# One query-weight load in place of two, and eight token tiles per blend in place of one

**Trace summary.** One profiled execution on the slowest core, in us unless ns is written; L12 is line 12 of the kernel. 1 busy time (PEld: TensorE's weight loads), 2 busy tenths in 40 slices (PEclk: granted clock), 3 DMA queues, 4 the chain that ended last, 5 costly groups with the idle time before them and its releaser, 6 DMA issues.

```text
span 3063.0 us, 37679 instructions; the slowest of 8 cores (3026.0 to 3063.0 us)
## 1 busy us (share of the span) xinstructions
PE 2271.0 (74%) x14858; PEld 1453.8 (47%) x14858; DVE 1135.6 (37%) x1393; ACT 712.2 (23%) x1232; POOL 143.5 (5%) x167
## 2 busy tenths in 40 slices
PE   0199799898998988950899999487347992455883
PEld 0044353452543534510788888233226881344773
DVE  0043303324233243255111111535336765655444
ACT  0021123323323323233011111032232222341221
POOL 4000000000000000001000100000000000000000
PEclk9999899999999999975899999599557995677987
DMA  8700142333343333123585680164102432103322
GB/s 109 111 1 1 42 62 83 83 96 96 72 107 76 76 105 84 60 69 45 69 97 67 70 97 1 23 124 103 54 0 83 156 121 82 55 1 97 124 84 110
DMA packets 190018, 229.53 MB, mean 75 GB/s; under 512 B 10515, under 2 KB 157972, under 8 KB 188820
## 3 DMA queue, kind: packets, MB, share of 16 engines
q0 software_dynamic: 129584, 109.08, 23.1%
q1 hardware_dynamic: 59108, 109.66, 11.5%
q10 hardware_dynamic: 1152, 8.39, 0.7%
HBM read 294.23 MB, written 8.39 MB: 99 GB/s over the span
## 4 chain that ended last, share of the span: by engine, by line
PE 65%; DVE 15%; DMA 10%; issue 3%; ACT 3%; DVEq 1%; POOL 1%; ACTq 0%; POOLq 0%; SPq 0%
PE ps_all L765 15%; PE ps_all L484 7%; PE ps_all L1116 7%; PE ps_all L464 7%; PE ps_all L321 7%; PE ps_all L1311 5%; PE ps_all L533 4%; PE ps_all L528 3%; PE ps_all L1018 2%; PE ps_all L551 2%; DMA wqb<-wqT 2%; DVE wdb L1274 2%; DMA wfd<-wdnT 2%; DMA xTb<-xT 1%; PE ps_all L427 1%
## 5 line engine op out<-in xcount | busy, mean ns | idle before, releaser
L765 PE MATMUL ps_all<-membuf,sigT 128*128 128x256 bf16 x4096 | 450.1, 274 | 41.8 <-DMA membuf<-mem 41.8
L765 PEld LDWEIGHTS ps_all<-membuf,sigT 128*128 128x128 bf16 x4096 | 402.2, 98 | 89.5 <-issue 41.9
L1311 PE MATMUL ps_all<-wdb,rtq 128*128 128x256 bf16 x2048 | 257.8, 294 | 93.6 <-DVE wdb L1274 54.5
L321 PE MATMUL ps_all<-xTb,wqb 128*128 128x512 bf16 x1024 | 224.3, 382 | 138.4 <-DMA wqb<-wqT 138.4
L1311 PEld LDWEIGHTS ps_all<-wdb,rtq 128*128 128x128 bf16 x2048 | 214.9, 105 | 136.3 <-issue 97.3
L1116 PE MATMUL ps_all<-wub,xqT 128*128 128x256 bf16 x2048 | 252.9, 290 | 23.0 <-DVE wub L978 9.6
L1116 PEld LDWEIGHTS ps_all<-wub,xqT 128*128 128x128 bf16 x2048 | 210.6, 103 | 64.0 <-issue 29.5
L484 PE MATMUL ps_all<-vw,xTb 128*128 128x256 bf16 x2048 | 228.2, 275 | 12.4 <-DVE lsT L436 12.4
L464 PE MATMUL ps_all<-xTb,kw 128*128 128x512 bf16 x1024 | 224.5, 381 | 16.6 <-DMA kw<-wkT 16.6
L321 PEld LDWEIGHTS ps_all<-xTb,wqb 128*128 128x128 bf16 x1024 | 100.7, 98 | 261.5 <-issue 142.7
L484 PEld LDWEIGHTS ps_all<-vw,xTb 128*128 128x128 bf16 x2048 | 201.5, 99 | 43.0 <-issue 18.0
(11 more groups left out here) (161 smaller groups left out, 1920.7 us busy)
## 6 DMA issues: line engine op xcount, KB each, us to landing
swst<-wupT SPq DMA_DIRECT2D x64, 512.0 KB, 4.6
swst<-wdnT SPq DMA_DIRECT2D x64, 512.0 KB, 4.1
membuf<-mem POOLq DMA_DIRECT2D x32, 1024.0 KB, 25.7
wfs<-wupT POOLq DMA_DIRECT2D x16, 1024.0 KB, 7.0
wfs<-wupT SPq DMA_DIRECT2D x16, 1024.0 KB, 6.6
wfd<-wdnT SPq DMA_DIRECT2D x16, 1024.0 KB, 6.7
wfd<-wdnT POOLq DMA_DIRECT2D x16, 1024.0 KB, 6.7
xTb<-xT POOLq DMA_DIRECT2D x64, 128.0 KB, 8.2
```

The costliest lines, as they stand in the source:

```text
L321: k.emit("tensor", lambda t, oc=oc, lc=lc, dc=dc, bank=bank: t.matmul(ps[bank][:, 0:CH], wqb[:, dc * D + oc * 128: dc * D + (oc + 1) * 128 ...
L765: k.emit("tensor", lambda t, ss=ss, m=m, dc=dc, bank=bank, buf=buf: t.matmul(ps[bank][:, 0:256], sigT[:, dc * OWN + ss * 128: dc * OWN + ( ...
L1311: k.emit("tensor", lambda t, ss=ss, ic=ic, bank=bank, buf=buf: t.matmul(ps[bank][:, 0:256], rtq[:, qbase(ss) + ic * 128: qbase(ss) + ic * ...
```

**Starting point.**

| What | us |
|---|---|
| Median of 2 runs | 3065.24 |
| Lowest and highest | 3059.87, 3070.62 |
| The profiled execution's own time | 3064.48 |
| Span of its slowest core (core 7) | 3063.0 |
| Spans of all cores | 3026.0 to 3063.0 |
| PE busy | 2271.0 (74%) |
| DVE (VectorE) busy | 1135.6 (37%) |
| ACT (ScalarE) busy | 712.2 (23%) |
| Mean granted TensorE clock, all cores | 0.868 to 0.875 |

**Task.**

```python
q = x @ w_q.T;  k = x @ w_k.T;  v = x @ w_v.T
mem_out   = _retrieve(q, memories, memory_norms)     # four memories of 2048 x 2048
local_out = _local_causal_attention(q, k, v)         # 16 heads
g = jax.nn.sigmoid(gate)
out = g * mem_out + (1.0 - g) * local_out
x = _layernorm(x + out @ w_o.T)
h = jnp.square(jax.nn.relu(_bitlinear(x, w_up)))     # 8-bit tokens, ternary weights
x = _layernorm(x + _bitlinear(h, w_down))
```

**Patch.** The query weights are loaded by one DMA, and the first matmul of each product waits for all of it.
The blend loop is turned: for each block of 128 features (oc), eight token tiles are transposed into one PSUM bank, side by side, and one VectorE instruction blends 1024 columns.
The buffer wub1 lies at another address, a tensor tnbg is declared that nothing uses, the helpers `emit_wfs_dma` and `emit_tern_up` are defined behind the output products in place of ahead of them (they are called where they were), and the second ternary conversion waits for the last output product as well.

```diff
         k.emit("gpsimd", lambda g: g.dma_start(
-            wqb[:, 0:8 * D].rearrange("p (c w) -> p c w", w=D),
-            wqT.ap()[0:1024, :].rearrange("(c p) w -> p c w", p=128)),
-            waits=k.ch(gld), inc=gld, inc_k=16)
-        wq_h0 = gld.n
-        k.chend(gld)
-        k.emit("gpsimd", lambda g: g.dma_start(
-            wqb[:, 8 * D:16 * D].rearrange("p (c w) -> p c w", w=D),
-            wqT.ap()[1024:2048, :].rearrange("(c p) w -> p c w", p=128)),
+            wqb[:].rearrange("p (c w) -> p c w", w=D),
+            wqT.ap().rearrange("(c p) w -> p c w", p=128)),
             waits=k.ch(gld), inc=gld, inc_k=16)
         wq_ld = gld.n
...
-                wts = [(gld, max(wq_h0, xchunk_ld[lc]))] + bank_w(bank)
+                wts = [(gld, max(wq_ld, xchunk_ld[lc]))] + bank_w(bank)
...
-                        waits=wts if dc == 0
-                        else ([(gld, wq_ld)] if dc == 8 else ()),
+                        waits=wts if dc == 0 else (),
...
-        for ss in range(8):
-            for oc in range(NCK):
-                bank = (ss * NCK + oc) % 2
-                wts = [(vve, memtok_v), (sld, consts_ld),
-                       (sdbg, dbg_gate1)] + bank_w(bank)
+        for oc in range(NCK):
+            bank = oc % 2
+            wts = [(vve, memtok_v), (sld, consts_ld),
+                   (sdbg, dbg_gate1)] + bank_w(bank)
+            for ss in range(8):
                 k.emit("tensor", lambda t, ss=ss, oc=oc, bank=bank: t.transpose(
-                    psb[bank][:, 0:128],
+                    psb[bank][:, ss * 128:(ss + 1) * 128],
                     memtok[:, ss * D + oc * 128: ss * D + (oc + 1) * 128],
-                    idb[:]), waits=wts, inc=tmm)
-                k.emit("vector", lambda v, ss=ss, oc=oc, bank=bank: v.scalar_tensor_tensor(
-                    attn_inT[:, oc * OWN + ss * 128: oc * OWN + (ss + 1) * 128],
-                    psb[bank][:, 0:128], gb[:, 0:1],
-                    lsT[:, oc * OWN + ss * 128: oc * OWN + (ss + 1) * 128],
-                    ALU.mult, ALU.add), waits=[(tmm, tmm.n), (vve, a2_v)],
-                    inc=vve)
-                bank_guard[bank] = (vve, vve.n)
+                    idb[:]), waits=wts if ss == 0 else (),
+                    inc=tmm if ss == 7 else None)
+            tpv = tmm.n
+            k.emit("vector", lambda v, oc=oc, bank=bank: v.scalar_tensor_tensor(
+                attn_inT[:, oc * OWN:(oc + 1) * OWN],
+                psb[bank][:, 0:1024], gb[:, 0:1],
+                lsT[:, oc * OWN:(oc + 1) * OWN],
+                ALU.mult, ALU.add), waits=[(tmm, tpv), (vve, a2_v)],
+                inc=vve)
+            bank_guard[bank] = (vve, vve.n)
...
-               ov.tensor("wub1", [128, NCK * 256], BF16, 6, 8, at=65536)]
+               ov.tensor("wub1", [128, NCK * 256], BF16, 6, 8, at=98304)]
...
+        tnbg = ov.tensor("tnbg", [128, 2048], BF16, 6, 6, at=65536)
...
-        emit_tern_up(1)
+        emit_tern_up(1, extra=[(tmm, b3_last)])
```

More of the change, by code:

```diff
@@ L943, in g_emit @@
             return gcc.n
[L945 to L983, removed]
         for ht in range(4):
@@ L1063, in build_program, with emit_wfs_dma, emit_tern_up @@
         b3_sse = last_s[0]
+        up_ld = {}
+        tern_half = {}
+        up_t = [0, 0]
+        tern_v = {}
+        def emit_wfs_dma(it):
+            lds = []
+            for dh in range(2):
+                sem = s_up if dh == 0 else s_sw[0]
+                qeng = "gpsimd" if dh == 0 else "sync"
+                w0 = [tern_half[(it - 1, dh)]] if it >= 1 else []
+                k.emit(qeng, lambda g, it=it, dh=dh: g.dma_start(
+                    wfs[:, dh * 2048:(dh + 1) * 2048].rearrange(
+                        "p (c w) -> p c w", w=256),
+                    wupT.ap()[dh * 1024:(dh + 1) * 1024,
+                              it * 256:(it + 1) * 256].rearrange(
+                        "(c p) w -> p c w", p=128)),
+                    waits=w0 + k.ch(sem), inc=sem, inc_k=16)
+                lds.append((sem, sem.n))
+                k.chend(sem)
+            up_ld[it] = lds
+        def emit_tern_up(it, eng="vector", extra=()):
+            buf = it % 2
+            em = v_emit if eng == "vector" else g_emit
+            sem = vve if eng == "vector" else gcc
+            tb = tnb if eng == "vector" else tnbg
+            for dh in range(2):
+                em(lambda v, dh=dh, tb=tb: v.tensor_scalar(
+                    tb[:, 0:2048], wfs[:, dh * 2048:(dh + 1) * 2048], -1.0,
+                    thrup[:, 0:1], ALU.mult, ALU.is_ge),
+                    waits=[up_ld[it][dh], (tmm, up_t[buf]),
+                           (vve, sw_v)] + list(extra))
+                tv = em(lambda v, dh=dh, buf=buf, tb=tb: v.scalar_tensor_tensor(
+                    wub[buf][:, dh * 2048:(dh + 1) * 2048],
+                    wfs[:, dh * 2048:(dh + 1) * 2048], thrup[:, 0:1],
+                    tb[:, 0:2048], ALU.is_ge, ALU.subtract))
+                tern_half[(it, dh)] = (sem, tv)
+            tern_v[it] = (sem, tv)
         emit_wfs_dma(0)
```

**Effect.** The edit saved 0.99% of the run time.

The changed kernel took 3037.25 us (median of 11 runs) against 3067.87 us for the kernel before, timed with it (10 runs). The ratio of the comparable runs is 0.9901, with a 95% interval of 0.9877 to 0.9924: about 30 us, or 1.0%, faster. Some executions of either kernel were disturbed (up to 3293.72 us); the ratios here leave them out, and so they need not equal the quotient of two medians.

A forecast was written before the change was run, and what follows sets the result against it. The prediction took the blend stage to be bound by VectorE's fixed instruction cost and handoffs, not TensorE's peak. From 3065 us it subtracted 33 for the blends and added 2.5 for the load: 3034 us, range 3015 to 3054.

The forecast's parts named there:

- the stage's length is the end's length: Blend stage: wos issue waits for the last blend, then TensorE waits 21.2 us; what the stage loses, the end gains.
- The blend's size: Blend stage: 16 blends of 1024 columns at 1.29 us each make it 23 us in place of 55.7, gaining 33.
- The allowance of 0.08 us between blends: Blend stage after the change: 0.08 us added to each of 16 blends of 1.29 us.
- What bound the stage: Blend stage before: VectorE's fixed cost per instruction and the handoffs set the pace, about 0.87 us per pair of tiles.
- the feared turn: Output products: TensorE stays at half clock, roughly 100 us grow to 200, about 3130 us; unlikely (over 2% slower: 0.02).
- the step that failed: Query-weight load: one transfer ends at about 141.4 us, eight matmuls (3.4 us) come behind it; about 2.5 us lost.

**Why the prediction was right, and where one term was off.**

The prediction was 3034 us, from 33 us gained in the blend stage and 2.5 us lost at the load of the query weights. The measured 3037.25 us lies in its range of 3015 to 3054. That it came so close is in part luck: between the profiled executions the mean span fell by 31.2 us, of which the blend stage gave 34.1 and the load 0.5, while the other stages took some 3 back. The prediction had no term for that loss, and its 2.5 us of loss at the load, which did not come, stood in the sum for it by chance.

**The main cause.** The time falls because the blend stage, which stands alone on the path, shrinks from 56.2 to 22.1 us, counted from the first transpose to the issue of the output weights, as a mean over the cores. With the turned blend alone the ratio was 0.9913 (0.9884 to 0.9942), near the full change's 0.9901 (0.9877 to 0.9924), and with the single load alone it was 0.9998 (0.9975 to 1.0021).

**That the stage's length is the end's length: right.** The issue of the output weights waits for the last blend, and TensorE then waits for them: 21.2 us before, 21.9 after. Behind the output products some 3 us were lost again (see below).

**The blend's size: right, 23 us forecast and 22.1 measured.** The width was priced by the slope between a 128-column blend (0.350 us) and a 256-column one (0.484 us), which gave 1.29 us for 1024 columns; it measured 1.280. The two rows differ in type as well (the wider one writes 4-byte values, the narrower one 2-byte values), so the slope could have been off for a reason that the prediction does not name. The allowance of 0.08 us between blends was not needed. The starts lie 1.27 us apart, since the next one begins a little before the last has ended.

**What bound the stage: right, and now in two parts.** The prediction named the fixed cost of each VectorE instruction and the handoffs, without parting them. With eight tiles per bank but still 128 narrow blends the stage took 34.9 us. So the handoffs, at which one engine waits for the other's semaphore, 128 of them made 16, were worth 21.3 us, and the wider instruction, added to that, 12.8. One blend's 0.35 us is not its price in a row: unhindered, narrow blends started every 0.258 us. Before, a pair of tiles took 0.87 us, 0.435 a tile, and the difference to 0.258 is the wait for the other engine: (0.435 - 0.258) x 128 = 22.7 us, near the 21.3 measured.

The Trainium skill ("VectorE: DVE Perf Modes", the section on the TRN2 errata) gives 120 cycles plus the columns at 0.96 GHz for an instruction from PSUM to SBUF. By that an estimate is 0.258 us for 128 columns and 1.19 us for 1024. The spacing of narrow blends here agrees (0.258 us). The wide one's does not quite (1.27 us), and neither duration does (0.344 and 1.280 us). The same section says that the latency of SBUF shows between instructions, so that many small tiles pay it once each; this case's 12.8 us for the width go the same way.

**The clock: the feared turn did not come.** TensorE was granted 0.50 (1.2 GHz) during the blends in both kernels, and its transposes hid behind the blends all the same: eight took 1.01 us. The output products went back to 0.98 in their first 100 us (0.95 before): their first 16 matmuls took 5.76 us (6.38 before) and the next 16 took 3.62 us in both.

**The load: the step that failed.** The prediction took the two halves' transfers as one piece of work, "so one transfer ends at about 141.4 us", only 0.6 us sooner than before, and charged 2.5 us for the eight matmuls that no longer run ahead. (Its own numbers, 3.4 less 0.6, give 2.8, and the eight took 3.57 us in its row.) It summed two durations that each hold a start and an end. As means over the cores, the weights were all there 54.8 us after the first issue before and 52.1 after: 2.7 us sooner, because the second half had been issued only when the first had landed, with about 5 us of thin DMA traffic between them on the slowest core. The query products behind the landing took 223.2 us in place of 221.0, so the eight matmuls cost 2.2 us. Together, from the issue to the last query product, the cores needed 275.7 us before and 275.2 after: no loss in place of 2.5 us, and the 0.5 us of gain is less than the cores differ among themselves. With the single load alone it was 275.3 us and the ratio 0.9998 (0.9975 to 1.0021). With both halves issued at once, on two semaphores, there was no thin stretch, the second half was there after 51.5 us, the early matmuls stayed, and the same stretch took 272.6 us.

The Trainium skill ("DMA: Bandwidth & Descriptors", the section on the anatomy of one DMA) puts the fixed part of a DMA at about 2.0 us, most of it the receipt of the last write. Here, on the slowest core before, the thin stretch is three slices of 1.75 us at 33, 0 and 37 GB/s, about 5 us, and issuing both halves at once made the landing 3.3 us earlier on the mean, so the seam cost more than 2.0 us. No run here shows how much of it is the receipt.

**What stays open.** From the last output product to the end the cores need 929.6 us before and 932.5 after. The three kernels with a shorter blend stage have 932.5 to 933.4, the three without 928.9 to 929.6. So some 3 to 4 us are given back. Single cores of one kernel differ by more than that (926.7 to 934.7 us before). Of the loss, the down projection holds about 2 in the full change (428.5 us before, 430.4 after, at granted clocks of 0.79 to 0.81 and of 0.78 to 0.80) and about 3 with the turned blend alone (431.7). Its cause was not isolated. The moved buffer, the unused tensor and the added wait were not tried alone; the kernel with the turned blend alone, which lacks them, is within 1.5 us of the full change from the first transpose to the end (1100.2 and 1098.7 us, against 1131.6 before), which leaves them no sizeable effect.

**What to carry to other kernels.**

Where two engines pass small tiles back and forth over two banks, fill a bank before handing it over: here the handoffs cost more (21.3 us) than the narrow instructions (12.8 us), and both went with one edit. The worth of it is read from what waits behind the stage; here a weight load and TensorE itself stood behind the last blend, so nearly all of it arrived. Two loads of which the second waits for the first are not one load cut in two: look for the hole in the DMA traffic between them before pricing a merge, and consider issuing both at once on semaphores of their own. Here that was worth 3.1 us up to the last query product, too little to show in the kernel's time (ratio 0.9999, 0.9976 to 1.0022).

**What the runs showed of the hardware that was not expected.**

- VectorE instructions out of PSUM overlapped here: blends of 128 columns that last 0.344 us start every 0.258 us, and those of 1024 columns that last 1.280 us start every 1.27 us. A duration in the profile overstates the price of one more in a row, by a third for the narrow ones and by under 1% for the wide ones; why they differ so is not shown.
- The seam between two chained DMAs of this size left about 5 us of thin or no traffic, more than the pause between the first landing and the second issue (0.5 us on core 7), and issuing both at once brought the second landing 3.3 us forward on the mean.
- The cores of one profiled execution differ more in the stages between the query products and the blend (1548 to 1560 us before) than this change's smaller term. Slowest core against slowest core the change looks like 36.4 us (3063.0 to 3026.6), while the means of all cores differ by 31.2.
